# Attention in rounds of two steps, maxima over pairs of keys, and inversion by logarithm, in a post-norm layer on 8 cores

## The edit

The loop goes in rounds of two steps: the scores of both, then the weighted sums of the round before, then two maximum passes. PSUM holds three pairs of banks, which scores and passes share in turn, in place of two score banks and four maximum banks. For units 1 to 3 the maximum is taken over pairs of keys: max(a, b) = ((a + b) + |a - b|) / 2: one matmul works on the sums of two keys and one on their differences (each with 64 rows and 512 columns), ScalarE takes the absolute value and VectorE adds and reduces in one instruction over 512 columns. Unit 0 keeps the plain form, with all 128 rows. VectorE adds its exponentials once a round, over three buffers, one of which is the running sum. The denominator's inverse is exp(-ln) on ScalarE with one refinement on GpSimd, and no longer a reciprocal. The keys' second copy, kb, has 65 rows and is copied from ka, without transposes of its own. The chores are spread anew over the rounds.

```diff
...
+ROUND = 2
+UNIT_ROUNDS = STEPS // ROUND
+ROUNDS = UNITS * UNIT_ROUNDS
+MAX_ROUNDS = (UNITS * PASSES - PASSES - LEAD) // ROUND
+LATE = MAX_ROUNDS * ROUND
+SUM_SLOTS = [3, 0]
+SLOTS = [1, 2, 4, 5]
+LOWEST = -3.0e38
...
+def max_pair(u, j):
+    n = u * PASSES + j
+    r = (n - PASSES - LEAD) // ROUND
+    if r < 0:
+        return 1 + n % 2
+    return (r + 2) % 3 if n % 2 == 0 else r % 3
+def score_pair(n):
+    if n < LATE:
+        return (n // ROUND + n % ROUND) % 3
+    return 1 - n % 2
...
-        sc = ps("sc", [P, 4, CHUNK])
-        trio = ps("trio", [P, 3, CHUNK])
+        pairs = ps("pairs", [P, 3, 2, CHUNK])
+        side_bank = ps("side", [P, CHUNK])
...
-                        stack = q_low[:, f * QT + i, g * PAIRS + 2 * r + hd, :, :].rearrange("p b d -> p (b d)")
-                        tr = nc.tensor.transpose(bank[:, at:at + P].bitcast(F32R), stack, ident_r[:, :])
+                        stack = q_low[:, f * QT + i, g * PAIRS + 2 * r + hd, 0:D + 1]
+                        tr = nc.tensor.transpose(bank[0:D + 1, at:at + P].bitcast(F32R), stack, ident_r[:, :])
...
-                if n >= 2:
+                k = n - PASSES - LEAD
+                if k >= 0 and k % 2 == 1:
+                    pe.wait_ge(probs_ready, 2 * k)
+                elif k >= 0:
+                    pe.wait_ge(maxed, n)
+                elif n >= 2:
                     pe.wait_ge(maxed, n - 1)
                 if u == 0 and j % TILES == 0:
@@ -503,12 +533,28 @@
                     pe.wait_ge(front_copied, count_to(("qa", 1, 1)))
                 if u >= 2 and j == 0:
                     pe.wait_ge(late_copied, 2 * (u - 1))
-                queries = slice(j % TILES * P, (j % TILES + 1) * P)
-                keys = slice(j // TILES * CHUNK, (j // TILES + 1) * CHUNK)
-                banks, kv = MAX_PAIRS[j % 2], u % KVH
-                nc.tensor.matmul(banks[:, 0, :], qa[0:D, u, 0, queries], ka[0:D, kv, keys], start=True, stop=True)
-                nc.tensor.matmul(banks[:, 1, :], qa[D:P, u, 1, queries], kb[D:P, kv, keys], start=True, stop=True)\
-                  .then_inc(max_ready, 1)
+                if u == 1 and j % (PASSES // 2) == 0:
+                    pe.wait_ge(sums_made, 1 + j // (PASSES // 2))
+                    pe.wait_ge(differences_made, 1 + j // (PASSES // 2))
+                if u == 2 and j % (PASSES // 2) == 0:
+                    pe.wait_ge(late_sums_made, 1 + j // (PASSES // 2))
+                    pe.wait_ge(differences_made, 3 + j // (PASSES // 2))
+                bank, kv = max_pair(u, j), u % KVH
+                if u == 0:
+                    queries = slice(j % TILES * P, (j % TILES + 1) * P)
+                    keys = slice(j // TILES * CHUNK, (j // TILES + 1) * CHUNK)
+                    for hd in range(2):
+                        mm = nc.tensor.matmul(pairs[:, bank, hd, :], qa[:, u, hd, queries], ka[:, kv, keys],
+                                              start=True, stop=True)
+                else:
+                    tile, hd = j % (PASSES // 2) // 2, j % 2
+                    queries = slice(tile * P, (tile + 1) * P)
+                    keys = slice(j // (PASSES // 2) * CHUNK, (j // (PASSES // 2) + 1) * CHUNK)
+                    nc.tensor.matmul(pairs[:, bank, 0, :], qa[0:D, u, hd, queries], k_pair[0:D, kv, keys],
+                                     start=True, stop=True)
+                    mm = nc.tensor.matmul(pairs[:, bank, 1, :], qa[D:P, u, hd, queries], k_pair[D:P, kv, keys],
+                                          start=True, stop=True)
+                mm.then_inc(max_ready, 1)
...
+                if n % 2 == 0 and 0 < n <= LATE:
+                    pe.wait_ge(probs_ready, 2 * n)
+                elif n % 2 == 1 and n <= LATE + 1:
+                    pe.wait_ge(maxed, PASSES + LEAD + n - 2 if n < LATE else UNITS * PASSES)
+                elif n > LATE:
+                    pe.wait_ge(probs_ready, 2 * (n - 1))
                 for hd in range(2):
                     if n == 0:
                         pe.wait_ge(front_copied, max(last_in_bank(hd), count_to(("qb", 0, hd))))
-                    if n >= 1:
-                        pe.wait_ge(probs_ready, 2 * (n - 1) + hd + 1)
-                    nc.tensor.matmul(SCORE_BANKS[hd], ka[:, kv, keys], qa[:, u, hd, :], start=True, stop=False)
-                    nc.tensor.matmul(SCORE_BANKS[hd], kb[:, kv, keys], qb[:, u % 2, hd, :], start=False, stop=True)\
+                    bank = pairs[:, score_pair(n), hd, :]
+                    nc.tensor.matmul(bank, ka[:, kv, keys], qa[:, u, hd, :], start=True, stop=False)
+                    nc.tensor.matmul(bank, kb[:, kv, keys], qb[0:D + 1, u % 2, hd, :], start=False, stop=True)\
                       .then_inc(scores_ready, 1)
...
+            for r in range(ROUNDS):
+                u, k = r // UNIT_ROUNDS, r % UNIT_ROUNDS
+                for t in (2 * k, 2 * k + 1):
                     scores(u, t)
...
-                    for v, j in ahead(u, t):
-                        row_max(v, j)
...
-                    if t >= 1:
-                        weighted_v(u, t - 1)
-                    elif u >= 1:
-                        weighted_v(u - 1, STEPS - 1)
-            weighted_v(UNITS - 1, STEPS - 1)
+                beside_scores(u, k)
+                if u == 0 and k == 4:
+                    gated_rank()
+                if u == 2 and 2 <= k < 6:
+                    low_rank(k - 2)
+                for n in (ROUND * (r - 1), ROUND * (r - 1) + 1):
+                    if n >= 0:
+                        weighted_v(n // STEPS, n % STEPS)
+                if k == 0 and u >= 1:
+                    denominators(u - 1)
+                for v, j in passes_of(r):
+                    row_max(v, j)
...
+            def absolute(u, j):
+                n = u * PASSES + j
+                act.wait_ge(max_ready, n + 1)
+                if n >= PASSES + 2:
+                    act.wait_ge(maxed, n - 1)
+                nc.scalar.activation(absd[:, n % 2, :], pairs[:, max_pair(u, j), 1, :], ACT.Abs).then_inc(abs_done, 1)
...
-            def exponentials(u, t):
+            def exponentials(u, t, parts):
                 n = u * STEPS + t
-                for hd in range(2):
-                    act.wait_ge(scores_ready, 2 * n + hd + 1)
-                    if hd == 0 and n >= RING:
+                width = 2 // parts
+                for i in range(parts):
+                    act.wait_ge(scores_ready, 2 * n + (i + 1) * width)
+                    if n == RING - 1:
+                        act.wait_ge(k_split, KEYCH)
+                    if i == 0 and n >= RING:
                         act.wait_ge(pv_done, n + 1 - RING)
                         act.wait_ge(sum_a, n + 1 - RING)
                         act.wait_ge(sum_b, n + 1 - RING)
-                    nc.scalar.activation(probs[:, t % RING, hd * CHUNK:(hd + 1) * CHUNK], SCORE_BANKS[hd], ACT.Exp,
-                                         scale=float(D) ** -0.5).then_inc(probs_ready, 1)
+                    source = pairs[:, score_pair(n), i * width:(i + 1) * width, :].rearrange("p b n -> p (b n)")
+                    nc.scalar.activation(probs(n)[:, i * width * CHUNK:(i + 1) * width * CHUNK], source, ACT.Exp,
+                                         scale=float(D) ** -0.5).then_inc(probs_ready, width)
+            def invert_denominator(u):
+                act.wait_ge(den_used, u + 1)
+                if u >= 1:
+                    act.wait_ge(factor_done, u)
+                nc.scalar.activation(inv_sb[:, :], e_sb[:, :], ACT.Ln).then_inc(den_logs, 1)
+                act.wait_ge(den_logs, u + 1)
+                nc.scalar.activation(inv_sb[:, :], inv_sb[:, :], ACT.Exp, scale=-1.0).then_inc(recip_done, 1)
...
+            def refine_inverse(u):
+                pool.wait_ge(recip_done, u + 1)
+                link(nc.gpsimd.tensor_tensor(e_sb[:, :], e_sb[:, :], inv_sb[:, :], ALU.mult))
+                link(nc.gpsimd.tensor_scalar(e_sb[:, :], e_sb[:, :], -1.0, 2.0, ALU.mult, ALU.add))
+                link(nc.gpsimd.tensor_tensor(e_sb[:, :], e_sb[:, :], inv_sb[:, :], ALU.mult))
...
+            def subtract_pairs(g, half):
+                dve.wait_ge(front_copied, count_to(("ka", g, 2 * half + 1)))
+                even, odd = tile_pairs(g, half)
+                nc.vector.tensor_tensor(pair_place(slice(D, P), g, half), even, odd, ALU.subtract)\
+                  .then_inc(differences_made, 1)
...
             def reduce_max(u, j):
                 n = u * PASSES + j
-                column = j % TILES * KEYCH + j // TILES
-                dve.wait_ge(max_ready, n + 1)
-                nc.vector.tensor_reduce(maxp[:, u % 2, column:column + PASSES + 1:PASSES], MAX_PAIRS[j % 2], AX_X,
-                                        ALU.max).then_inc(maxed, 1)
+                banks = pairs[:, max_pair(u, j), :, :]
+                if u == 0:
+                    column = j % TILES * KEYCH + j // TILES
```

(132 more changed lines are left out.)

402 lines of the change are left out of this document (185 added, 217 removed).

## What the kernel has to compute

```python
# x: (2, 2048, 256); 8 query heads, 2 key heads of 64; rotary on 16 of 64
x = L0_attn_hidden_states
x = layernorm(x + attn(x)); x = layernorm(x + ffn(x))
# attn
q, gate, k, v = x @ Wq (split in two), x @ Wk, x @ Wv       # q, k with partial rotary
scores = einsum(q, k) / sqrt(64)
out = softmax(scores) @ v
attn = (out * silu(gate)) @ Wo
# ffn
scale = clip(mean(abs(w), axis=1), 1e-5)
tern = clip(round(w / scale), -1, 1)
bitlinear(x, w) = x @ (tern * scale).T
h = bitlinear(x, w_fc) + gate * (x @ v.T @ fast_b.T @ u.T)
ffn = bitlinear(relu(h) ** 2, w_proj)
```

## The kernel as it stood

| | |
|---|---|
| time, median of 3 runs | 262.13 us (259.88 to 263.42) |
| profiled execution, its own time | 260.98 us |
| its span, slowest core | 259.0 us |
| TensorE busy | 244.5 us (94%) |
| VectorE busy | 209.1 us (81%) |
| ScalarE busy | 134.5 us (52%) |
| GpSimd busy | 126.4 us (49%) |
| maximum pass on VectorE, 128x1024, 64 of them | 76.7 us, 1217 ns each |
| VectorE's half of the running sums, 56 | 56.4 us, 1006 ns each |
| GpSimd's half, 56 | 75.6 us, 1350 ns each |
| exponentials, 128x512, 128 of them | 69.5 us, 596 ns each |
| reciprocals in the loop, 128x128, 12 | 11.3 us, 943 ns each |
| granted TensorE clock, mean over the eight cores | 0.992 to 0.998 |

### Its profile

The page is one execution under the profiler, slowest core; times in us unless marked ns, Lnnn a source line. Parts: engine busy times, 40 slices in busy tenths (PEclk is TensorE's granted clock), DMA queues, the critical chain, the costliest instruction groups (busy, mean ns, idle before and its releaser), DMA issues.

```text
span 259.0 us, 3627 instructions; the slowest of 8 cores (256.1 to 259.0 us)
## 1 busy us (share of the span) xinstructions
PE 244.5 (94%) x1256; PEld 141.4 (55%) x1256; DVE 209.1 (81%) x298; ACT 134.5 (52%) x265; POOL 126.4 (49%) x112
## 2 busy tenths in 40 slices
PE   8798989999999999999999999999999999998890
PEld 8586776864534444334453433445445554497890
DVE  1166969576779999799999979988789599789675
ACT  0467877755655554346444433466645267553250
POOL 5046466425445553455833445864354397346130
PEclk9999999999999999999999999999999999999997
DMA  6981000070000002000000200000200000000001
GB/s 151 188 276 47 0 4 0 13 185 1 0 4 0 0 0 81 3 1 0 0 3 0 82 0 0 3 0 0 82 0 3 0 0 0 1 3 0 3 20 61
DMA packets 6081, 7.85 MB, mean 30 GB/s; under 512 B 704, under 2 KB 4432, under 8 KB 6064
## 3 DMA queue, kind: packets, MB, share of 16 engines
q1 hardware_dynamic: 5392, 7.03, 9.7%
q10 hardware_dynamic: 672, 0.59, 1.0%
HBM read 7.10 MB, written 0.52 MB: 29 GB/s over the span
## 4 chain that ended last, share of the span: by engine, by line
PE 68%; DVE 16%; issue 6%; DMA 4%; POOL 2%; ACT 2%; SPq 0%; DVEq 0%; POOLq 0%; ACTq 0%
PE ob L539 21%; PE trio L526 14%; PE trio L527 10%; PE sc L509 8%; DMA xT_sb<-in_xT 4%; PE trio L408 4%; DVE acc L333 3%; DVE maxp L1267 2%; PE ob L408 2%; PE trio L549 2%; DVE q_low L1360 2%; DVE e_sb L1341 1%; POOL k_stack L1075 1%; PE sc L632 1%; DVE xT_sb L1314 1%
## 5 line engine op out<-in xcount | busy, mean ns | idle before, releaser
L880 ACT ACTIVATE probs<-trio 128x512 f32<-128x512 f32 x128 | 69.5, 596 | 77.8 <-PE trio L527 77.5
L333 POOL TENSOR_TENSOR acc<-acc,probs 128x512 f32<-128x512 f32 x56 | 75.6, 1350 | 66.8 <-ACT probs L880 66.4
L1267 DVE TENSOR_REDUCE maxp<-sc 128x2 f32<-128x1024 f32 x64 | 76.7, 1217 | 19.1 <-PE sc L510 18.7
L539 PE MATMUL ob<-probs,v_sb 128*64 128x512 f32 x256 | 68.7, 616 | 0.0
L333 DVE TENSOR_TENSOR acc<-acc,probs 128x512 f32<-128x512 f32 x56 | 56.4, 1006 | 7.1 <-ACT probs L880 5.2
L526 PE MATMUL trio<-qa,kab 128*128 128x512 f32 x128 | 57.1, 446 | 0.0
L526 PEld LDWEIGHTS trio<-qa,kab 128*128 128x128 f32 x128 | 23.9, 187 | 53.7 <-ACT probs L880 34.3
L527 PE MATMUL trio<-qb,kab 128*128 128x512 f32 x128 | 50.6, 395 | 0.0
L509 PE MATMUL sc<-kab,qa 64*128 64x512 f32 x64 | 30.0, 486 | 0.7 <-DVE maxp L1267 0.6
L510 PE MATMUL sc<-kab,qa 64*128 64x512 f32 x64 | 29.9, 485 | 0.0
L527 PEld LDWEIGHTS trio<-qb,kab 128*128 128x128 f32 x128 | 24.1, 188 | 2.9
(11 more groups left out here) (199 smaller groups left out, 361.0 us busy)
## 6 DMA issues: line engine op xcount, KB each, us to landing
xT_sb<-in_xT SPq DMA_DIRECT2D x3, 512.0 KB, 10.5
w_nat<-in_w_fc SPq DMA_DIRECT2D x2, 512.0 KB, 4.0
w_nat<-in_w_proj SPq DMA_DIRECT2D x2, 512.0 KB, 3.7
xT_sb<-in_xT SPq DMA_DIRECT2D x2, 256.0 KB, 7.7
wqg_sb<-in_wq SPq DMA_DIRECT2D x2, 256.0 KB, 10.0
wqg_sb<-in_wq SPq DMA_DIRECT2D x1, 512.0 KB, 10.8
wo_sb<-in_wo SPq DMA_DIRECT2D x1, 512.0 KB, 11.1
xT_sb<-in_x SPq DMA_DIRECT2D x2, 256.0 KB, 3.3
```

The costliest lines, as they stand in the source:

```text
L333: eng.tensor_tensor(total, total, part, ALU.add).then_inc(summed, 1)
L539: mm = nc.tensor.matmul(ob[hd * D:(hd + 1) * D, :], v_sb[:, t, kv * D:(kv + 1) * D], probs[:, t % RING, hd * CHUNK:(hd + 1) * CHUNK], star ...
L880: nc.scalar.activation(probs[:, t % RING, hd * CHUNK:(hd + 1) * CHUNK], SCORE_BANKS[hd], ACT.Exp, scale=float(D) ** -0.5).then_inc(probs_r ...
L1267: nc.vector.tensor_reduce(maxp[:, u % 2, column:column + PASSES + 1:PASSES], MAX_PAIRS[j % 2], AX_X, ALU.max).then_inc(maxed, 1)
```

## On the chip

The kernel now needs 4.9% more time.

The changed kernel takes 276.29 us (median of 4 runs, 273.23 to 279.66) against 261.11 us for the kernel before beside it. Two of the four runs, 277.56 and 279.66 us, were in a slower state of the chip, and its ratio to the kernel before is taken without them: 1.0487, 95% interval 1.0334 to 1.0641. It is slower. The profiled execution took 273.23 us, its span is 271.4 us on the slowest core against 259.0 us.

The account below looks back on a forecast made before the run. TensorE was taken to have no gap before, and rounds with passes to be held at 5.0 us by three bank pairs. Gains of 3, 3 and 2 us less 2 for chores made 6 off 262: 256 us, range 247 to 267.

Parts of the forecast that it names:

- long VectorE and GpSimd chores: Thresholds, comparisons and refinement on VectorE and GpSimd now hold a bank pair: 2 us lost.
- the sum: All gains and losses of the prediction together: 6 us off 262, giving 256 us.
- the ring: Odd step's scores wait for the round before's first maximum: 5.0 us a round; 22 rounds win 3 us, 11 if hidden.
- TensorE's own work: Two steps' scores, weighted sums and passes on TensorE: 4.63 us a round instead of 5.14.
- The strongest rival: New reduction well over 1 us or slowed by GpSimd, 5.5 us a round, stalling chores: near 269 us; slower 0.16.
- The first score: The front, before the loop: eight transposes and copies of kb fewer, first unit's passes one after the other: about 2 us won.
- The eight rounds behind the passes: Rounds without maximum passes, counted as ten in the prediction: 0.3 us won each, 3 us.
- The tail: The end of the kernel: stays as it was, no gain or loss.
- the rows: Earlier measured timings the prediction was built on, such as matmul starts, passes in a row and a 679 ns two-input operation.

## Review

### Why the prediction was wrong

The forecast was 256 us (247 to 267). The kernel took 276.3 us, and its ratio to the kernel before was 1.049.

**The main cause.** After the change TensorE has three pairs of PSUM banks for scores and maximum passes, and one bank, side, for the small products of the loop. The four low-rank products of unit 2 go through that one bank, one a round. Each waits until VectorE has read out what lies there (the denominator's part for the first product, the product before for the others), and VectorE does this behind a 1.91 us sum of exponentials. TensorE, whose order is fixed too, stands idle 1.9 to 2.0 us four times, and 1.7 us once more when the low queries' transposes wait for the last combination: 9.6 us. Behind these waits its granted clock fell. On the slowest core it was 0.67 to 0.83 over four of the five rounds, and 0.50 (1.2 GHz instead of 2.4) from 177.1 to 181.4 us, where eight weighted-sum matmuls took 3.68 us instead of 1.94. The five rounds took 43.7 us there, 39.9 to 40.1 us on six of the other cores, and 25.4 us before the change, when only one of the four products lay in them. With the combinations moved ahead of the sums (the mended order), and nothing else changed, they took 26.6 us on every core at a clock of 1.00, and the kernel was at 0.989 of the time before (0.968 to 1.011). With three of the four products left out and VectorE's order untouched, the three rounds freed of the reuse took 4.7 to 5.0 us each, so it is the reuse of the bank behind the sum, not VectorE's load.

How much of this the clock took is an estimate. A round with one such wait took 7.3 to 7.5 us where the clock was 1.00, so five would take some 37 us. By that, about 10.4 of the 17.1 us between 43.7 and 26.6 are the waits and some 0.2 us a round beside them. About 6.7 us came with the lower clock on the slowest core, and about 3 us on the six.

The Trainium skill, TensorE: Matmul & The Clock Gate, Part 1, says that the array's clock is throttled by default and that activity releases the throttle, with half rate as the other state; the 0.50 between 177.1 and 181.4 us, right behind an idle time of 1.9 us, agrees with the half rate.

**The step that failed.** The prediction gave long VectorE and GpSimd chores 2 us, since they would "hold a bank pair". It asked which chores were longer than VectorE's free time in a round, and not who waits for each chore. A combination of 0.9 us fits in the free time with ease. But TensorE stood waiting for it in the middle of its round, while VectorE had a sum to make first. The kernel before had not this wait: its four products went into four separate maximum banks, which were free by then, and none had idle time ahead of it. That the change gave those banks away stood in the diff. In place of the 2 us the five rounds lost 17.1 us on the slowest core and 13.4 us on six others, against the same work in the mended order.

**The term that the prediction left out altogether** was the clock. It held 1.00 throughout the loop before, and the sum has no term for it. Here 9.6 us of waiting cost 17.1 us on the slowest core.

**What held: the ring.** This is the circle through the three bank pairs: maximum pass, absolute value, reduction, and the next scores into the same banks. It was forecast at 5.0 us a round and was 5.03 us. TensorE's own work was forecast at 4.63 us a round; with the absolute values left out it took 4.60 to 4.61 us. The reduction took 688 ns (0.7 us forecast) and the absolute value 597 ns (0.6). The strongest rival, a reduction of well over 1 us and a ring of 5.5, did not come; its time, 269 us, was nearer than the forecast, but by chores that stall at another bank than the ring's.

**What held in part: the other terms.** The first score came 3.5 us earlier between the two slowest cores (2 forecast), but 1.3 us earlier between the medians of the eight (53.3 and 52.0 us). It came anywhere from 50.4 to 57.3 us over the cores of the changed kernel and its variants, so this term is not settled. The eight rounds behind the passes were won by 4.6 us, but three of the four low-rank products lay in them before and lie ahead of them now. These eight and the five rounds ahead of them together, in the mended order, won 3.5 us. The 18 rounds ahead of the low-rank products won 0.2 us on the slowest core and lost 1.3 to 1.5 us on six others, where the ring alone would have won about 2.5. In one of them the low queries of unit 1 wait 2.0 us for the low part of v. It took 7.4 us against 5.6 before, and 8.9 to 9.1 us on the six, where the clock fell behind the wait. With that part moved ahead of its sum the round took 5.5 us, and the 18 rounds won 2.1 us on every core.

The tail was forecast the same and was 2.4 us longer on the slowest core, but only some 1.0 us on six others (39.9 to 40.1 us, against 38.9 to 39.2 before). Of this, 0.8 us is the way from the last round's scores to the denominators (6.73 us against 5.97), as the weighted sums of four steps now stand behind them instead of two. The slowest core's clock stood at 0.50 from 251.8 to 255.2 us, right behind a wait of 1.1 us. All eight cores had this wait, before the change too.

**Where the good of the change is.** With the two orders mended (combinations and the low part of v ahead of the sums) the eight cores' spans had a median of 251.9 us, against 257.7 before: 5.8 us, where the sum said 6. Four runs took 254.2 to 259.3 us. The layout in rounds is worth about what the rows said. What it lost, it lost at a bank that the forecast did not look at, and that the forecast's number holds for the mended kernel does not make it right for this one.

The Trainium skill, Perfetto Trace Analysis, section "Identifying the Most-Contended Engine", says that TensorE's matmul busy share is a poor measure of how near it is to its limit; the trace before agrees: it was busy in all of 100 to 200 us with 5.14 us for two steps, and the matmuls of two steps took 4.61 us in rounds once the absolute values no longer held them.

### What to carry to other kernels

When a change merges buffers, list for each one that is left all who write it and, for each writer, what the last reader has to do first in its own engine's order. A short operation behind a long one holds up another engine by the long one's time, though both engines have time to spare; put what another engine waits for ahead of what nobody waits for. And price a wait of TensorE with the clock in mind, by the slowest core: five waits of 1.7 to 2.0 us, 9.6 us in all, cost 13.4 us on six cores and 17.1 us on the slowest.

### What the runs showed of the hardware

The granted clock was at one of two levels in these traces, 1.00 or 0.50; the 0.67 to 0.83 of a round is a mean of both. It did not fall after each wait, nor on all cores alike. Behind the same 2.0 us wait for the low part of v it fell on six of the changed kernel's eight cores (8.9 to 9.1 us for the round) and not on two (7.4 us).

Shorter waits were no safe ones. With five waits of 1.0 to 1.4 us, one a round, the clock stayed at 1.00 on seven of eight cores, and these 6.3 us of waits cost 7.2 us against the mended order. But behind the single wait of 1.35 us in the kernel without absolute values it fell on six of eight cores. No length of wait is shown below which the clock holds.

GpSimd and VectorE did not slow each other in the new reductions: the sum over three buffers took 1.92 us with GpSimd at work over most of it and 1.91 us with GpSimd idle, and the maximum 0.69 us either way.
